# GpSimd's scale products wait for VectorE's nibble unpacking in a gated attention kernel

## The chip, the cores and the metric

The kernel runs on the 8 cores of one Trainium2 chip, every core with the same program on its own tokens. The metric is the device time in microseconds (us) of the slowest core. Each core has TensorE (PE in the profile, with its weight loads as PEld), VectorE (DVE), ScalarE (ACT), GpSimd (POOL) and SyncE (SP, which issues the DMAs here). They run independently and meet only at semaphores.

## What is computed

The reference, cut to what matters:

```python
xn = layernorm(x)                                   # x [4, 1024, 512]
s = causal_alibi_attention(xn)                      # 16 heads of 32, Wqkv, Wo
w_gu = fp4(gate_up_packed) * scales                 # [2816, 512], one scale per 128 inputs
w_down = fp4(down_packed) * scales                  # [512, 1408]
h = silu(xn @ w_gate.T) * (xn @ w_up.T)
y = h @ w_down.T
x = x + s * silu(y / rms(y))
```

The weights of the feed-forward part come as 4-bit codes, eight in a 32-bit word, with a 16-bit scale per group of 128 inputs and output row.

## The kernel before

Each core takes half the query tiles of one sequence (4 tiles of 128 rows) and all its 8 key tiles. A prologue loads and normalises the tokens, forms the values and the first queries and keys, and turns the first four weight pieces. Then a main loop of 66 steps follows: 64 steps are one query tile of one head each (scores, masked maximum, exponent, transposes, product with the values), and between them PE runs the pieces of the feed-forward part, the later queries and keys, and the turning of the 4-bit weights, by a plan made when the program is built. Every engine walks through the same steps in its own program, in its own order, and may run ahead of the others as far as the semaphores let it.

The weights are decoded in 9 batches (k = 0 to 8), six for gate and up, three for down. For a batch

- VectorE (`decode(k, half)`) unpacks the nibbles of up to 16 blocks with integer instructions from SBUF to SBUF: half 0, the even nibbles, is L1033, L1034 and L1041, each adding 1 to `bits`; half 1, the odd ones, is L1038 and L1041, each adding 1 to `bits`, and L1046, which shifts all of it and adds 1 to `codes`. So `bits` stands at 5k + 3 after the even half of batch k, and `codes` at k + 1 after all.
- GpSimd (`lay_scales(k, q)`, q = 0 to 3) writes a quarter of the batch's diagonal matrices: the identity times a scale for each of 4 blocks, one multiplication of 128 x 512 (L548), each adding 1 to `diag_done`. In the trace its output bears the name `x_region`, its inputs `ident` and `scales_in`.
- PE (`turn_weights`, L676) multiplies codes by diagonal matrices, which turns and scales them in one step, once `codes` and `diag_done` say that the batch is there.
- ScalarE copies the turned block out of PSUM. Its low part is then made either by VectorE (L1010) or, for the pieces that are turned in odd steps, by GpSimd (`dec_to_lo`, L533). The next turning of the same PSUM bank waits for VectorE's or ScalarE's read.

Batch 0 and 1 lie in the prologue. Batches 2 to 8 start at steps 2, 6, 12, 16, 28, 33 and 38: VectorE unpacks the even half in that step and the odd half two steps later, GpSimd writes one quarter in each of four steps from it, and the turning begins six or more steps later. In VectorE's program the unpacking comes behind the masked maximum, the low parts of the probabilities and the other reads of its step. GpSimd's queue holds, around the products, the low parts of queries and keys (`qk_to_lo`, L525), of the hidden activations (L574) and of turned weights (L533), and the scaling of a finished head (L557 to L566). GpSimd is not told where VectorE stands: it starts a product when its queue comes to it. VectorE's weight splitting (L999) is another instruction that reads SBUF alone; its instructions L1010, L1064, L1081, L1088 and L1093 read PSUM.

Of the kernel before, what the change touches and what calls it, by code (L numbers as in the profile page):

```python
# [107 lines left out]
def gated_attention_ffn(nc, x, wqkv, colb_t, bv, wo, bo, gu_packed, gu_scales, dn_packed, dn_scales,  # L108
# [118 lines left out]
    with ExitStack() as ctx:  # L227
# [3 lines left out]
        def sem(name):  # L231
            return ctx.enter_context(nc.semaphore(name))
# [106 lines left out]
        bits = sem("bits")  # L339
        codes = sem("codes")  # L340
# [169 lines left out]
        def _(pool):  # L510
# [24 lines left out]
            def lay_scales(k, q):  # L535

                _, _, no, ng = batches[k]
                n = no * ng // 4
                if q == 0:
                    if k < 2:  # L540

                        pool.wait_ge(unit_full, unit["x", NT - 1] + 1)
                        pool.wait_ge(ident16_done, 1)
                        pool.wait_ge(scales_loaded, 32)
                    else:

                        pool.wait_ge(unit_full, unit["dec", first_dec[k - 1] - 1] + 1)
                nc.gpsimd.tensor_tensor(  # L548
                    diag[k % 2][:, q * n * P:(q + 1) * n * P].rearrange("p (b e) -> p b e", b=n),
                    ident16[:, :].unsqueeze(1).broadcast_to([P, n, P]),  # L550
                    scales_in[:, scale_at[k] + q * n:scale_at[k] + (q + 1) * n].unsqueeze(2).broadcast_to([P, n, P]),
                    ALU.mult).then_inc(diag_done, 1)
# [48 lines left out]
            for q in range(4):  # L601
                lay_scales(0, q)
# [3 lines left out]
            qk_to_lo(2)  # L606
            dec_to_lo(1)
            lay_scales(1, 0)
            dec_to_lo(2)
            lay_scales(1, 1)  # L610
            dec_to_lo(3)
            lay_scales(1, 2)
# [650 lines left out]
```

## Time and profile before

| | before |
|---|---|
| time, median of 3 runs | 265.73 us (265.56 to 265.99) |
| time of the profiled execution | 266.23 us |
| span of its slowest core (the trace) | 264.4 us |
| spans of the 8 cores | 262.6 to 264.4 us |
| PE busy | 243.0 us (92%) |
| VectorE busy | 199.4 us (75%) |
| ScalarE busy | 180.7 us (68%) |
| GpSimd busy | 127.8 us (48%) |
| granted TensorE clock, mean per core | 0.984 to 0.994 |

All trace times are from the start of the slowest core's span. "Idle before" is the time that an engine stood still ahead of an instruction, with the instruction that ended it. Ends of matmuls are modelled.

### The profile page before, as it was taken

How to read it: one execution, taken by the hardware profiler on the slowest of the kernel's cores; microseconds unless marked ns; L12 is line 12 of the kernel's file. 1: busy time of each engine (PE TensorE's matmuls, PEld its weight loads, DVE VectorE, ACT ScalarE, POOL GpSimd, SP SyncE). 2: the span in 40 equal slices, each digit the busy share in tenths (PEclk: the TensorE clock that was granted, in tenths of full speed). 3: DMA queues.
4: the chain of work that ended last, by engine and by line, in shares of the span. 5: the costliest groups of instructions: out<-in, count | busy, mean ns of one | idle time of the engine just before them, and what ended most of it. 6: DMA issues, size and time to landing. Idle time of an engine off the chain costs nothing.

```text
span 264.4 us, 5538 instructions; the slowest of 8 cores (262.6 to 264.4 us)
## 1 busy us (share of the span) xinstructions
PE 243.0 (92%) x1931; PEld 143.7 (54%) x1931; DVE 199.4 (75%) x429; ACT 180.7 (68%) x378; POOL 127.8 (48%) x157
## 2 busy tenths in 40 slices
PE   5298989999897979999999998999999999999994
PEld 2134534456564646666666664655666655666541
DVE  4377986677898898877788879797788668777335
ACT  2414357668978778976887986968787679678320
POOL 1012987825668258553162965647131331305783
PEclk9869999999999999999999999999999999999999
DMA  6998501220202020232011120202024210220004
GB/s 161 285 277 171 148 0 48 73 51 11 62 0 60 4 59 5 61 97 60 12 50 32 30 65 0 60 2 60 2 60 171 53 37 24 60 103 0 4 0 159
DMA packets 14763, 17.28 MB, mean 65 GB/s; under 512 B 3088, under 2 KB 9360, under 8 KB 14608
## 3 DMA queue, kind: packets, MB, share of 16 engines
q1 hardware_dynamic: 14736, 16.93, 23.7%
q8 instruction: 16, 0.26, 0.4%
q14 instruction: 11, 0.09, 0.1%
HBM read 9.58 MB, written 1.05 MB: 40 GB/s over the span
## 4 chain that ended last, share of the span: by engine, by line
PE 62%; DVE 14%; ACT 10%; issue 5%; DMA 4%; SPq 2%; POOL 1%; ACTq 0%; DVEq 0%; POOLq 0%
PE work L655 33%; PE pt L647 11%; PE ops L760 5%; DVE pt_sb L1010 4%; DMA h_region<-in_wqkv 3%; PE longs L740 3%; PE pt L676 2%; ACT scores_sb L870 2%; ACT pt_sb L844 2%; PE longs L774 2%; PE work L693 2%; PE shorts L740 1%; DVE xT L1008 1%; DVE scores_sb L1064 1%; PE work L774 1%
## 5 line engine op out<-in xcount | busy, mean ns | idle before, releaser
L1010 DVE SCALAR_TENSOR_TENSOR pt_sb<-pt,pt_sb 128x512 f16<-128x512 f32 (+1 forms) x96 | 54.8, 597 | 27.5 <-ACT pt_sb L844 27.0
L655 PE MATMUL work<-xT,wgu_sb 128*128 128x512 f16 x264 | 64.5, 379 | 0.3 <-POOL wgu_sb L533 0.3
L870 ACT ACTIVATE scores_sb<-scores_sb,mn 128x256 f32<-128x256 f32 (+1 forms) x64 | 52.7, 824 | 2.4 <-DVE mn L1064 2.4
L844 ACT ACTIVATE pt_sb<-pt 128x512 f16<-128x512 f32 (+1 forms) x96 | 46.4, 516 | 10.8 <-PE pt L647 10.6
L647 PE MATMUL pt<-ident,scores_sb 128*128 128x128 f32 x320 | 46.1, 274 | 1.1 <-DVE pt_sb L1010 0.7
L647 PEld LDWEIGHTS pt<-ident,scores_sb 128*128 128x128 f32 x320 | 37.1, 141 | 13.3 <-issue 5.4
L655 PE MATMUL work<-xT,wqkv_sb 128*128 128x512 f16 x144 | 35.1, 379 | 0.8 <-issue 0.6
L655 PEld LDWEIGHTS work<-xT,wgu_sb 128*128 128x128 f16 x264 | 23.6, 98 | 21.7 <-issue 0.8
L548 POOL TENSOR_TENSOR x_region<-ident,scales_in 128x512 f16<-128x512 f16 (+2 forms) x36 | 35.1, 989 | 0.1
L1064 DVE CUSTOM_DVE_ANT_0 scores_sb<-longs,dist 128x1024 f32<-128x1024 f32 (+1 forms) x32 | 34.3, 1073 | 0.0
L574 POOL TENSOR_TENSOR h_region<-th,h_region 128x512 f16<-128x512 f32 x11 | 12.7, 1158 | 40.4 <-ACT h_region L918 40.4
L655 PE MATMUL work<-wqkv_sb,h_region 128*128 128x512 f16 x132 | 31.4, 379 | 0.0
L760 PEld LDWEIGHTS ops<-vals,pt_sb 128*128 128x128 f16 x640 | 27.4, 98 | 4.5
L760 PE MATMUL ops<-vals,pt_sb 128*128 128x64 f16 x640 | 29.1, 193 | 0.0
L525 POOL TENSOR_TENSOR qk_nat<-tf,qk_nat 128x512 f16<-128x512 f32 x12 | 14.5, 1208 | 19.6 <-ACT qk_nat L863 19.6
L655 PE MATMUL work<-wqkv_sb,xT 128*128 128x512 f16 x84 | 19.2, 379 | 1.1 <-DVE xT L1008 1.1
L655 PEld LDWEIGHTS work<-xT,wqkv_sb 128*128 128x128 f16 x144 | 13.0, 98 | 13.3 <-issue 0.8
L676 PE MATMUL pt<-x_region,code_bits 128*128 128x128 f16 x132 | 13.1, 219 | 6.4 <-DVE wgu_sb L1010 4.3
L533 POOL TENSOR_TENSOR wgu_sb<-x_region,wgu_sb 128x512 f16<-128x512 f32 (+1 forms) x14 | 15.5, 1104 | 6.3 <-ACT wgu_sb L886 6.3
L655 PEld LDWEIGHTS work<-wqkv_sb,h_region 128*128 128x128 f16 x132 | 12.0, 98 | 11.6
L1064 DVE CUSTOM_DVE_ANT_0 scores_sb<-shorts,dist 128x256 f32<-128x256 f32 (+1 forms) x32 | 17.5, 546 | 0.1
L740 PE MATMUL longs<-k,q 128*128 128x512 f16 x64 | 17.4, 353 | 0.0
(87 smaller groups left out, 346.8 us busy)
## 6 DMA issues: line engine op xcount, KB each, us to landing
k<-qk_nat SPq DMA_DIRECT2D x64, 64.0 KB, 2.0
h_region<-in_wqkv SPq DMA_DIRECT2D x12, 256.0 KB, 8.7
q<-qk_nat SPq DMA_DIRECT2D x64, 32.0 KB, 1.9
x_region<-in_x SPq DMA_DIRECT2D x3, 512.0 KB, 10.0
x_region<-in_wo SPq DMA_DIRECT2D x1, 1024.0 KB, 6.7
x_region<-in_x SPq DMA_DIRECT2D x1, 1024.0 KB, 7.0
out<-x_region SPq DMA_DIRECT2D x4, 256.0 KB, 2.1
code_region<-in_gu_packed SPq DMA_DIRECT2D x1, 704.0 KB, 8.7
```

Source lines behind the costliest of these rows:

```text
L525: nc.gpsimd.tensor_tensor(qk_nat[:, buf, 1, cols], tf[:, i % 2, :], qk_nat[:, buf, 0, cols], ALU.subtract).then_inc(qk_lo, 1)
L533: nc.gpsimd.tensor_tensor(lo, staged[:, n % 2, 0:dec_width(d)], hi, ALU.subtract).then_inc(dec_lo, 1)
L548: nc.gpsimd.tensor_tensor(diag[k % 2][:, q * n * P:(q + 1) * n * P].rearrange("p (b e) -> p b e", b=n), ident16[:, :].unsqueeze(1).broadca ...
L647: mm = nc.tensor.transpose(pt[u % 2][:, i * P:(i + 1) * P], source(i), ident[:, :])
L655: mm = nc.tensor.matmul(dst, *terms[i], start=(i == 0), stop=(i == n - 1))
L676: mm = nc.tensor.matmul(pt[u % 2][:, b * P:(b + 1) * P], codes_of, diag[k % 2][:, block * P:(block + 1) * P], start=True, stop=True)
L740: mm = nc.tensor.matmul(slots[s % 2][:, c:e], q4[:, h % 2, i * P:(i + 1) * P], k4[:, h % 2, c:e], start=True, stop=True)
L760: mm = nc.tensor.matmul(dst, pt_sb[:, place, c, b * P:(b + 1) * P], vals[:, t, h * 2 * DH:(h + 1) * 2 * DH], start=(t == 0 and c == 0), st ...
L844: nc.scalar.activation(dst, src, ACT.Copy, scale=scale).then_inc(unit_hi, 1)
L870: nc.scalar.activation(scores_of[n], scores_of[n], ACT.Exp, bias=mn[:, s % 4:s % 4 + 1], scale=-1.0, accum_out=sums[:, h % 2, TILE[n]:TILE ...
L1010: nc.vector.scalar_tensor_tensor(out=dst, in0=src, scalar=scale, in1=hi, op0=ALU.mult, op1=ALU.subtract).then_inc(unit_lo, 1)
L1064: nc.vector.tensor_tensor_reduce(scores_of[n], slots[s % 2][:, 0:WIDTH[n]], dist[:, S - WIDTH[n]:S], -SLOPES[s // QT] / QK_SCALE ** 2, 3e3 ...
```

## The change

Four lines are added to `lay_scales`: the first two quarters of a batch wait until `bits` says that VectorE has unpacked that batch's even nibbles, and the last two until `codes` says that it has unpacked all of them.

```diff
                 _, _, no, ng = batches[k]
                 n = no * ng // 4
+                if q < 2:
+                    pool.wait_ge(bits, 5 * k + 3)
+                else:
+                    pool.wait_ge(codes, k + 1)
                 if q == 0:
                     if k < 2:
```

No instruction changes its place in any engine's queue. GpSimd's queue at the end of the prologue's normalisation, from the scaling of the value bias on, in the kernel before, with what each instruction waits for:

```order
L600 TENSOR_SCALAR bv_sb<-bv_sb 128x512 [waits bias_in]
L548 TENSOR_TENSOR x_region<-ident,scales_in 128x512 [waits scales_loaded,ident16_done,unit_full]
L548 TENSOR_TENSOR x_region<-ident,scales_in 128x512 x3
L525 TENSOR_TENSOR qk_nat<-tf,qk_nat 128x512 [waits qk_hi] x2
L533 TENSOR_TENSOR wgu_sb<-x_region,wgu_sb 128x512 [waits dec_hi]
```

The same place in the changed kernel, where the lines stand four later:

```order
L604 TENSOR_SCALAR bv_sb<-bv_sb 128x512 [waits bias_in]
L552 TENSOR_TENSOR x_region<-ident,scales_in 128x512 [waits ident16_done,scales_loaded,unit_full,bits]
L552 TENSOR_TENSOR x_region<-ident,scales_in 128x512 [waits bits]
L552 TENSOR_TENSOR x_region<-ident,scales_in 128x512 [waits codes] x2
L525 TENSOR_TENSOR qk_nat<-tf,qk_nat 128x512 [waits qk_hi] x2
L533 TENSOR_TENSOR wgu_sb<-x_region,wgu_sb 128x512 [waits dec_hi]
```

The four products stand where they stood, and two of them now have a wait on `bits` and two on `codes`; the two `qk_to_lo` behind them are held with them.

## Rows read from the trace of the kernel before

**Rows 1.** The profile page, part 1: busy time of each engine.
```profile
PE 243.0 (92%) x1931; PEld 143.7 (54%) x1931; DVE 199.4 (75%) x429; ACT 180.7 (68%) x378; POOL 127.8 (48%) x157
```

**Rows 2.** Groups by line and form, VectorE: instructions, busy us, mean ns, idle before.
```profile
L1046 DVE TENSOR_SCALAR code_bits<-code_bits 128x512 uint32<-128x512 uint32 x7 | 6.5, 928 | 0.2
```

**Rows 3.** Timeline of VectorE, prologue: start us, us, instruction, [idle before].
```profile
32.28 0.28 DVE L1034 TENSOR_SCALAR code_bits<-code_region 128x256 uint32<-128x256 uint32 x1
32.60 0.42 DVE L1041 SCALAR_TENSOR_TENSOR code_bits<-raised,code_bits 128x256 uint32<-128x256 uint32 x1
...
35.42 0.86 DVE L1038 TENSOR_SCALAR code_bits<-code_region 128x256 uint32<-128x256 uint32 x1
...
42.83 0.43 DVE L1046 TENSOR_SCALAR code_bits<-code_bits 128x512 uint32<-128x512 uint32 x1
...
46.26 1.30 DVE L999 SCALAR_TENSOR_TENSOR wqkv_sb<-h_region,wqkv_sb 128x512 f16<-128x512 f32 x1
```

**Rows 4.** Timeline of GpSimd, prologue.
```profile
33.10 4.08 POOL L548 TENSOR_TENSOR x_region<-ident,scales_in 128x512 f16<-128x512 f16 x4
...
39.73 1.16 POOL L525 TENSOR_TENSOR qk_nat<-tf,qk_nat 128x512 f16<-128x512 f32 x1 [1.26 <-ACT qk_nat L863]
...
43.72 1.16 POOL L525 TENSOR_TENSOR qk_nat<-tf,qk_nat 128x512 f16<-128x512 f32 x1 [1.53 <-ACT qk_nat L863]
```

**Rows 5.** Timeline of PE, prologue: the first turning and the matmuls behind it.
```profile
38.81 0.40 PE L676 MATMUL pt<-x_region,code_bits 128*128 128x128 f16 x4 [0.62 <-DVE code_bits L1046]
39.41 2.76 PE L655 MATMUL work<-xT,wqkv_sb 128*128 128x512 f16 x12 [0.20 <-DVE vals L1081]
```

**Rows 6.** Timeline of VectorE, steps 4 to 8 (batches 2 and 3).
```profile
65.89 1.14 DVE L1041 SCALAR_TENSOR_TENSOR code_bits<-code_region,code_bits 128x256 uint32<-128x256 uint32 x1
...
71.48 1.29 DVE L1010 SCALAR_TENSOR_TENSOR pt_sb<-pt,pt_sb 128x512 f16<-128x512 f32 x2 [1.18 <-ACT pt_sb L844]
...
79.63 1.30 DVE L1046 TENSOR_SCALAR code_bits<-code_bits 128x512 uint32<-128x512 uint32 x1
```

**Rows 7.** Timeline of GpSimd, step 8.
```profile
79.49 1.16 POOL L574 TENSOR_TENSOR h_region<-th,h_region 128x512 f16<-128x512 f32 x1 [1.85 <-ACT h_region L918]
```

**Rows 8.** Timeline of VectorE, step 12 (batch 4, even half).
```profile
92.95 1.12 DVE L1034 TENSOR_SCALAR code_bits<-code_region 128x256 uint32<-128x256 uint32 x1
94.11 1.14 DVE L1041 SCALAR_TENSOR_TENSOR code_bits<-raised,code_bits 128x256 uint32<-128x256 uint32 x1
95.18 0.68 DVE L1010 SCALAR_TENSOR_TENSOR wgu_sb<-pt,wgu_sb 128x512 f16<-128x512 f32 x1
```

**Rows 9.** Timeline of GpSimd, the same place.
```profile
92.84 2.13 POOL L548 TENSOR_TENSOR x_region<-ident,scales_in 128x512 f16<-128x512 f16 x2
```

**Rows 10.** Timeline of PE, step 13.
```profile
96.00 0.38 PE L676 MATMUL pt<-x_region,code_bits 128*128 128x128 f16 x4 [1.47 <-DVE wgu_sb L1010]
```

**Rows 11.** Timeline of ScalarE, step 13.
```profile
96.42 0.60 ACT L883 ACTIVATE x_region<-pt 128x512 f32<-128x512 f32 x1 [1.12 <-PE pt L676]
```

**Rows 12.** Timeline of VectorE, step 35 (batch 7, odd) and step 38 (batch 8).
```profile
162.04 1.27 DVE L1046 TENSOR_SCALAR code_bits<-code_bits 128x512 uint32<-128x512 uint32 x1
...
172.66 0.88 DVE L1034 TENSOR_SCALAR code_bits<-code_region 128x192 uint32<-128x192 uint32 x1
```

**Rows 13.** Timeline of GpSimd, steps 34 and 35, then step 38.
```profile
159.15 2.04 POOL L548 TENSOR_TENSOR x_region<-ident,scales_in 128x512 f16<-128x512 f16 x2
161.78 1.25 POOL L533 TENSOR_TENSOR wqkv_sb<-x_region,wqkv_sb 128x512 f16<-128x512 f32 x1 [0.59 <-ACT wqkv_sb L886]
...
171.79 1.63 POOL L548 TENSOR_TENSOR x_region<-ident,scales_in 128x384 f16<-128x384 f16 x2
```

**Rows 14.** Timeline of PE, steps 36 and 39.
```profile
165.20 0.38 PE L676 MATMUL pt<-x_region,code_bits 128*128 128x128 f16 x4 [1.09 <-DVE pt_sb L1010]
...
175.02 0.85 PE L647 MATMUL pt<-ident,scores_sb 128*128 128x128 f32 x6 [0.30 <-DVE pt_sb L1010]
```

**Rows 15.** Busy time by stretch: core, us, PE, PEld, DVE, ACT, POOL, PEclk, DMA share, GB/s.
```profile
104.00:157.00 53.00, 53.00 (x471) 33.70 (x470) 42.17 (x102) 44.70 (x97) 26.20 (x36) 1.00 0.18 47
```

## The prediction, made before the changed kernel ran

> **What bounds the kernel now.** The first view is the page's part 1: PE is busy for 92% of the span [rows 1], so time can only be won where PE stands still, and what is won there counts in full if PE is the bound behind it. The second is the table by stretch: from 104 to 157 us PE is busy for 53.00 of 53.00 us [rows 15], so a microsecond won before 104 is handed on to the end. The third is the timeline of each engine around the batches. There PE's gaps lie just behind VectorE's unpacking, and the row that ends them is a VectorE instruction of the step: 0.62 us before the first turning [rows 5], 1.47 us before the turning at 96.00 [rows 10], 1.09 and 0.30 us at 165.20 and 175.02 [rows 14].
>
> The unpacking itself has two speeds. Where GpSimd rests, L1034 takes 0.28 us, L1041 0.42 and L1046 0.43 [rows 3]. The seven full-width L1046 average 0.93 us [rows 2], because several took about 1.3 us, and each slow one overlaps a GpSimd instruction: L1034 and L1041 of batch 4 take 1.12 and 1.14 us [rows 8] beside two products that run from 92.84 to 94.97 [rows 9]; L1046 of batch 7 takes 1.27 us [rows 12] beside a `dec_to_lo` at 161.78 [rows 13]. VectorE's instructions that read PSUM do not show it: L1010 right behind takes its 0.68 us [rows 8]. So an unpacking instruction stands still while a GpSimd instruction runs.
>
> The Trainium skill says the same as a rule (SBUF — State Buffer, "Who interferes with whom"): VectorE's second pair of SBUF ports is shared with GpSimd, and the first to start holds it for its whole instruction. By that rule every microsecond of a product that overlaps an unpacking instruction is lost to VectorE; the 1.12 us beside a product agrees.
>
> **The change part by part.** It adds 36 waits on GpSimd and removes nothing; a wait that is already met is costed at nothing. It can only win what VectorE loses to the scale products, not what it loses to GpSimd's other instructions. Place by place:
>
> Batch 0, prologue. The even half ends at 32.60 + 0.42 = 33.02, before the first product starts at 33.10 [rows 3, 4], so two products stay where they are, to about 35.14 (4.08 / 4 = 1.02 us each). The odd half starts at 35.42 [rows 3] and now runs alone: 0.28 + 0.42 + 0.43 and two gaps of about 0.04 (as from 32.56 to 32.60) give 36.6 instead of about 38.75, where PE is let go [rows 5]. Products three and four then run from about 36.7 to 38.7, or 39.1 if the next batch's unpacking stretches them. Before, the turning waited for the codes until 38.81; now it waits for the diagonals until 38.75 to 39.15. The 0.20 us wait behind it, for a VectorE read [rows 5], goes. I take a gain of 0.1 us, between -0.3 and +0.3. GpSimd is 1.5 to 1.9 us late after this; it idled 1.26 + 1.53 us before the next `qk_to_lo` [rows 4], which swallows that, so the DMAs of queries and keys that SP holds for them are not late.
>
> Batch 1 and the batches 5 and 6: nothing to win. What is slow there overlaps `qk_to_lo` and `dec_to_lo`, and where a product waits now (batches 2 and 6, even), GpSimd had nothing to do.
>
> Batch 2, odd half: L1041 takes 1.14 us [rows 6], so 0.72 us come back to VectorE. But VectorE waits 1.18 us for ScalarE right afterwards, at 71.48 [rows 6], and that wait only grows. Gain 0, at most 0.7.
>
> Batch 3: its long one is L1046 at 79.63, 1.30 us [rows 6], beside the low part of the activations at 79.49 [rows 7], which the change doesn't touch. Gain 0.
>
> Batch 4, even half: two products are held until the half is through. L1034 goes from 1.12 to 0.28 and L1041 from 1.14 to 0.42 us: 1.56 us. L1010 at 95.18 [rows 8], on which PE waits 1.47 us [rows 10], comes 1.5 us earlier. PE then starts its turning without that gap, and next ScalarE is late: it had idled 1.12 us for this turning [rows 11] and has no more than that to give. Gain 1.12 us, at most 1.47.
>
> Batch 7, odd half: the third product moves behind `codes`, and the `dec_to_lo` that blocked L1046 stands behind it in the queue. L1046 goes from 1.27 to 0.43: 0.84 us, less than PE's gap of 1.09 [rows 14]. Gain 0.84. The `dec_to_lo` moves from 161.78 [rows 13] to 162.04 + 0.43 + 1.02, about 163.5, 1.7 us late; its readers are PE's down products from step 48 on and ScalarE's reuse of the buffer four steps later, which covers it.
>
> Batch 8, even half: L1034 takes 0.88 us on three quarters of the width [rows 12] beside two products [rows 13], at least 0.60 too much. PE's gap behind it is 0.30 [rows 14]. Gain 0.30.
>
> Sum: 0.1 + 0 + 1.12 + 0.84 + 0.30 = 2.36 us. The profiled execution took 266.23 us, so its like would take 263.9; it lies 0.5 us above the median of the runs, 265.73, from which the forecast is 263.4 us.
>
> **The rivals.**
>
> 1. The order flips elsewhere, a larger gain. In batch 3 the unpacking starts 0.14 us after the GpSimd instruction that stops it (79.63 against 79.49) [rows 6, 7]. If the shifts bring it ahead, it costs 0.43 instead of 1.30 us, another 0.87, and the time is 262.5. For it: the margin is small. Against it: both hang on the same ScalarE instructions, so they move together. The Trainium skill has it (same page and section) that the order of issue decides who is blocked; by that this place is a toss and not a loss for good.
>
> 2. The conflict moves on. A product that now starts behind the unpacking meets the next instruction of VectorE that reads SBUF alone: the weight splitting took 1.30 us in the prologue [rows 3] beside a product, and it stands close behind batch 3's unpacking in steps 7 to 10. One or two such blocks, at most 1.02 us each, would leave a gain of 0.4 to 1.4: 264.4 to 265.3, say 264.9. Against it: only batch 3 has them near, and VectorE has pauses there.
>
> 3. The waits do nothing: the slow instructions are slow for another cause, or PE's gaps are closed by some other engine at once. Then 265.7. Against it stand rows with and without overlap.
>
> 4. Slower: the held queue. GpSimd runs its queue in order, so what stands behind a held product is late too. At two places the lateness is more than the idle time of the one row before the next instruction: 1.9 us in the prologue against 1.26 [rows 4], and 1.7 us at step 35 against 0.59 [rows 13]. If both reached PE in full, through late queries and keys or a late low part, 3.6 us would be lost against 2.3 won: 267.0. It decides from the point where the lost microseconds pass 2.4; below that it only eats into the gain. Against it: the second idle stretch of 1.53 us [rows 4] and the distance of the readers of the `dec_to_lo`.
>
> **How the numbers follow.** Forecast 62%, rival 1 13%, rival 2 13%, rival 3 6%, rival 4 6%. The likeliest time is 263.4. The range takes in rival 1 (262.5) and the upper bounds of batches 2 and 4 on one side, rival 2 up to 265.0 on the other: 262.3 to 265.0; what lies outside is rivals 3 and 4 and the tails of 1 and 2, under 2 in 10. About 0.2%, 0.5 us, is what a measurement of this kernel can tell from no change. Faster by more than that: the forecast, rival 1 and nearly all of rival 2, 86%; within it: rival 3 and a rest of 2, 8%; slower: 6%.
>
> **What would show it.** In the profile after, L1034, L1041 and L1046 of batches 0 (odd), 2 (odd), 4 (even), 7 (odd) and 8 (even) should take 0.25 to 0.43 us, while L1046 of batch 3 stays at about 1.3. The mean of the seven full-width L1046 should fall from 0.93 to about (0.93 x 7 - 2 x 0.84) / 7 = 0.69 us, if those of batches 0 and 7 both lose what batch 7's has too much. PE's gap before the turning of step 13 should be under 0.4 us, and that of step 36 about 0.25. The prologue's first turning should start at about 38.8 to 39.2 and be released by GpSimd. PE should stay busy throughout the stretch that was 104 to 157 us. The forecast is wrong if PE's gaps stay although the unpacking is fast, if the prologue's turnings start later than 39.5, or if new waits on L533 or L525 appear on PE.

## The result

| | before | after |
|---|---|---|
| time | 265.64 us median (265.43 to 265.99) | 263.36 and 262.56 us |
| ratio | | 0.9898, 95% interval 0.9866 to 0.9929 |
| span of the slowest core, profiled execution | 264.4 us | 261.6 us |
| VectorE busy | 199.4 us | 195.6 us |
| PE busy | 243.0 us (92%) | 243.7 us (93%) |
| GpSimd busy | 127.8 us | 127.3 us |

The change makes the kernel 1.0% faster, 2.7 us (1.9 to 3.6); forecast were 2.4. Two other runs of the changed kernel fell under a lower clock on one die and are left out.

### The profile after

Lines from `lay_scales` on stand four later than before: L1038 is the former L1034, L1042 the former L1038, L1045 the former L1041, L1050 the former L1046, L552 the products (L548), L680 the turning (L676). First the page's part 1 of the changed kernel, which answers to [rows 1].

```profile
PE 243.7 (93%) x1931; PEld 144.0 (55%) x1931; DVE 195.6 (75%) x429; ACT 180.3 (69%) x378; POOL 127.3 (49%) x157
```

VectorE's group of the last unpacking instruction after (columns as in [rows 2]).

```profile
L1050 DVE TENSOR_SCALAR code_bits<-code_bits 128x512 uint32<-128x512 uint32 x7 | 4.8, 683 | 0.2
```

Its mean falls from 928 to 683 ns; the prediction had about 690. The timeline of VectorE after shows which of them became fast: batch 0 (odd), batch 1 (even), batch 2 (odd), batch 3, batch 4 (even, then odd), batch 7 (odd), batch 8 (even).

```profile
35.54 0.28 DVE L1042 TENSOR_SCALAR code_bits<-code_region 128x256 uint32<-128x256 uint32 x1
...
36.32 0.43 DVE L1050 TENSOR_SCALAR code_bits<-code_bits 128x512 uint32<-128x512 uint32 x1
...
37.93 1.12 DVE L1038 TENSOR_SCALAR code_bits<-code_region 128x256 uint32<-128x256 uint32 x1
...
65.69 0.42 DVE L1045 SCALAR_TENSOR_TENSOR code_bits<-code_region,code_bits 128x256 uint32<-128x256 uint32 x1
...
71.28 1.29 DVE L1014 SCALAR_TENSOR_TENSOR pt_sb<-pt,pt_sb 128x512 f16<-128x512 f32 x2 [1.89 <-ACT pt_sb L848]
...
74.73 0.80 DVE L1003 SCALAR_TENSOR_TENSOR wqkv_sb<-h_region,wqkv_sb 128x512 f16<-128x512 f32 x1
...
79.50 1.26 DVE L1050 TENSOR_SCALAR code_bits<-code_bits 128x512 uint32<-128x512 uint32 x1
...
92.80 0.28 DVE L1038 TENSOR_SCALAR code_bits<-code_region 128x256 uint32<-128x256 uint32 x1
93.11 0.43 DVE L1045 SCALAR_TENSOR_TENSOR code_bits<-raised,code_bits 128x256 uint32<-128x256 uint32 x1
...
99.48 1.31 DVE L1050 TENSOR_SCALAR code_bits<-code_bits 128x512 uint32<-128x512 uint32 x1
...
160.64 0.43 DVE L1050 TENSOR_SCALAR code_bits<-code_bits 128x512 uint32<-128x512 uint32 x1
...
170.23 0.25 DVE L1038 TENSOR_SCALAR code_bits<-code_region 128x192 uint32<-128x192 uint32 x1
```

Batches 4, 7 and 8 lost their slow instructions ([rows 8, 12]: 1.12, 1.14, 1.27 and 0.88 us). Batch 2 lost its one too, and VectorE's wait for ScalarE behind it grew from 1.18 [rows 6] to 1.89 us. Batch 3's stays, and so does the last one of batch 4. Batch 1 became slower: its L1038 at 37.93 takes 1.12 us, where L1034 took 0.28 at 39.47 before. GpSimd's timeline after, at the same places.

```profile
36.82 2.08 POOL L552 TENSOR_TENSOR x_region<-ident,scales_in 128x512 f16<-128x512 f16 x2 [1.52 <-DVE code_bits L1050]
...
79.28 1.20 POOL L578 TENSOR_TENSOR h_region<-th,h_region 128x512 f16<-128x512 f32 x1 [1.74 <-ACT h_region L922]
...
93.61 2.04 POOL L552 TENSOR_TENSOR x_region<-ident,scales_in 128x512 f16<-128x512 f16 x2 [0.89 <-DVE code_bits L1045]
...
161.14 1.04 POOL L552 TENSOR_TENSOR x_region<-ident,scales_in 128x512 f16<-128x512 f16 x1 [2.35 <-DVE code_bits L1050]
162.14 1.16 POOL L533 TENSOR_TENSOR wqkv_sb<-x_region,wqkv_sb 128x512 f16<-128x512 f32 x1
```

The products now wait, 0.89 us in batch 4 and 2.35 in batch 7, and run in 1.02 to 1.04 us each. PE's timeline after answers to [rows 5, 10, 14].

```profile
39.01 0.38 PE L680 MATMUL pt<-x_region,code_bits 128*128 128x128 f16 x4 [0.70 <-issue]
...
81.51 0.38 PE L680 MATMUL pt<-x_region,code_bits 128*128 128x128 f16 x4 [1.69 <-DVE wgu_sb L1014]
...
94.28 0.38 PE L680 MATMUL pt<-x_region,code_bits 128*128 128x128 f16 x4
...
101.54 0.38 PE L680 MATMUL pt<-x_region,code_bits 128*128 128x128 f16 x4 [0.62 <-DVE wgu_sb L1014]
...
162.96 0.38 PE L680 MATMUL pt<-x_region,code_bits 128*128 128x128 f16 x4 [0.25 <-DVE pt_sb L1014]
```

The gap of 1.47 us before step 13's turning is gone, that of 1.09 at step 36 is 0.25, and the one of 0.30 at step 39 has no row any more. The gaps at 81.51 and 101.54 stand behind the two unpackings that stayed slow.

### Three stretches

What an execution needs before the first unpacking differs between cores and executions by up to 4 us (the first unpacking instruction starts between 29.0 and 33.0 us), more than the change is worth. From that instruction on the eight cores agree. So each profile is cut at three marks (the first unpacking instruction, the first matmul of the gate pieces, a turning late in the main loop), here in the timelines of VectorE and PE of the kernel before.

```profile
32.08 0.28 DVE L1033 TENSOR_SCALAR raised<-code_region 128x256 uint32<-128x256 uint32 x1
```

```profile
51.46 1.89 PE L655 MATMUL work<-xT,wgu_sb 128*128 128x512 f16 x8 [0.31 <-POOL wgu_sb L533]
...
184.30 0.38 PE L676 MATMUL pt<-x_region,code_bits 128*128 128x128 f16 x4 [0.17 <-DVE pt_sb L1010]
```

First unpacking to first gate product: 51.46 - 32.08 = 19.38 us. From there to the turning at 184.30: 132.84. The rest to the span's end: about 80.1. The table has the median of the 8 cores for every kernel, us; the cores lie within 0.07 us of it in the first two stretches (except for `first_late`, 22.60 to 23.00) and within 0.2 in the third.

| kernel | prologue | middle | rest | ratio to before (95% interval) |
|---|---|---|---|---|
| before | 19.38 | 132.82 | 80.12 | |
| after | 19.08 | 130.18 | 80.16 | 0.9898 (0.9866 to 0.9929) |
| `even_only` | 19.44 | 131.03 | 80.17 | 0.9936 (0.9920 to 0.9952) |
| `odd_only` | 19.08 | 132.00 | 80.17 | 0.9946 (0.9930 to 0.9962) |
| `batches_478` | 19.39 | 130.16 | 80.18 | 0.9893 (0.9875 to 0.9911) |
| `other_batches` | 19.07 | 132.86 | 80.23 | 1.0004 (0.9991 to 1.0017) |
| `hold_items` | 19.07 | 128.62 | 80.16 | 0.9826 (0.9813 to 0.9839) |
| `start_together` | 19.38 | 132.09 | 80.16 | 0.9982 (0.9970 to 0.9994) |
| `three_late` | 20.12 | 130.18 | 80.12 | 0.9929 (0.9907 to 0.9952) |
| `first_late` | 22.84 | 130.17 | 80.16 | 1.0057 (1.0042 to 1.0073) |

The change wins 0.30 us in the prologue and 2.64 in the middle, and nothing after.

### The profile page after: what moved, and what is told of

Read it like the earlier page. It is cut to its first block, busy times and chain, and to the rows that moved or that the text cites. A ratio compares the mean times of both kernels' runs of the same rounds, so it can differ in the third digit from the quotient of the medians.

```text
span 261.6 us, 5547 instructions; the slowest of 8 cores (259.3 to 261.6 us)
## 1 busy us (share of the span) xinstructions
PE 243.7 (93%) x1931; PEld 144.0 (55%) x1931; DVE 195.6 (75%) x429; ACT 180.3 (69%) x378; POOL 127.3 (49%) x157
## 4 chain that ended last, share of the span: by engine, by line
PE 69%; ACT 11%; DVE 7%; issue 6%; DMA 3%; POOL 2%; SPq 1%; ACTq 0%; DVEq 0%; POOLq 0%
PE work L659 39%; PE pt L651 11%; PE ops L764 5%; PE longs L744 3%; DMA h_region<-in_wqkv 3%; DVE pt_sb L1014 3%; ACT scores_sb L874 3%; PE pt L680 3%; ACT pt_sb L848 2%; PE work L697 2%; PE longs L778 2%; PE shorts L744 2%; ACT x_region L887 1%; PE work L778 1%; PE shorts L778 1%
## 5 line engine op out<-in xcount | busy, mean ns | idle before, releaser
L552 POOL TENSOR_TENSOR x_region<-ident,scales_in 128x512 f16<-128x512 f16 (+2 forms) x36 | 34.5, 969 | 19.3 <-DVE code_bits L1045 13.4
L1068 DVE CUSTOM_DVE_ANT_0 scores_sb<-longs,dist 128x1024 f32<-128x1024 f32 (+1 forms) x32 | 34.4, 1075 | 0.0
L764 PE MATMUL ops<-vals,pt_sb 128*128 128x64 f16 x640 | 29.1, 193 | 0.0
L525 POOL TENSOR_TENSOR qk_nat<-tf,qk_nat 128x512 f16<-128x512 f32 x12 | 14.6, 1219 | 9.7 <-ACT qk_nat L867 7.6
L1068 DVE CUSTOM_DVE_ANT_0 scores_sb<-shorts,dist 128x256 f32<-128x256 f32 (+1 forms) x32 | 17.5, 548 | 0.1
L533 POOL TENSOR_TENSOR wgu_sb<-x_region,wgu_sb 128x512 f16<-128x512 f32 (+1 forms) x14 | 15.4, 1098 | 3.8 <-ACT wgu_sb L890 3.8
L680 PE MATMUL pt<-x_region,code_bits 128*128 128x128 f16 x132 | 13.0, 218 | 3.7 <-DVE wgu_sb L1014 2.3
```

The source lines that it names most:

```text
L525: nc.gpsimd.tensor_tensor(qk_nat[:, buf, 1, cols], tf[:, i % 2, :], qk_nat[:, buf, 0, cols], ALU.subtract).then_inc(qk_lo, 1)
L533: nc.gpsimd.tensor_tensor(lo, staged[:, n % 2, 0:dec_width(d)], hi, ALU.subtract).then_inc(dec_lo, 1)
L552: nc.gpsimd.tensor_tensor(diag[k % 2][:, q * n * P:(q + 1) * n * P].rearrange("p (b e) -> p b e", b=n), ident16[:, :].unsqueeze(1).broadca ...
L680: mm = nc.tensor.matmul(pt[u % 2][:, b * P:(b + 1) * P], codes_of, diag[k % 2][:, block * P:(block + 1) * P], start=True, stop=True)
L764: mm = nc.tensor.matmul(dst, pt_sb[:, place, c, b * P:(b + 1) * P], vals[:, t, h * 2 * DH:(h + 1) * 2 * DH], start=(t == 0 and c == 0), st ...
L1068: nc.vector.tensor_tensor_reduce(scores_of[n], slots[s % 2][:, 0:WIDTH[n]], dist[:, S - WIDTH[n]:S], -SLOPES[s // QT] / QK_SCALE ** 2, 3e3 ...
```

## The experiments

Two theories stood against each other: by the **place** theory the gain is what PE's gaps behind three unpackings give back; by the **amount** theory it goes with all the time that VectorE gets back.

**The change again**, on the chip of the next three.

> The changed kernel once more, as the measure for the other runs of this chip. Both theories expect the earlier result again: about 1.0% under the kernel before (the kernel before at 265.6 us, this at 262.6 to 263.4).

Measured: 262.96 us, ratio 0.9898 (0.9876 to 0.9919), the same.

**One half of the waits at a time.** `even_only`:

```diff
                 if q < 2:
                     pool.wait_ge(bits, 5 * k + 3)
-                else:
-                    pool.wait_ge(codes, k + 1)
```

> Only the wait of the first two products on the even nibbles is kept. Place theory (the gain is what PE's gaps behind three unpackings give back): batch 4's 1.2 us and batch 8's 0.6 us remain, 1.8 us in all, so 263.8 us where the kernel before takes 265.6; PE's gap before the turning of step 13 stays closed, L1046 of batch 7 stays at about 1.27 us. Rival, the amount theory (the gain goes with all the time that VectorE gets back, wherever it lies): the even halves return about 2.4 of 6.1 us of unpacking, so 40% of 2.7 us, 1.1 us, 264.5 us.

`odd_only`:

```diff
-                if q < 2:
-                    pool.wait_ge(bits, 5 * k + 3)
-                else:
+                if q >= 2:
                     pool.wait_ge(codes, k + 1)
```

> Only the wait of the last two products on all nibbles is kept. Place theory: batch 7's 0.84 us and some 0.2 us of the prologue remain, 1.0 us, so 264.6 us where the kernel before takes 265.6; the gap of about 1.5 us before the turning of step 13 is back. Amount theory: the odd halves return about 3.7 of 6.1 us of unpacking, 60% of 2.7 us, 1.6 us, so 264.0 us. If the two halves don't add up to the whole, the waits act on each other.

Measured: `even_only` 264.14 us, 1.70 us under before (1.3 to 2.1); `odd_only` 264.43, 1.44 us under (1.0 to 1.9). The middle stretch is clearer: 1.79 us won by the even waits, 0.82 by the odd ones, together 2.61 of the whole change's 2.64. VectorE and PE of `even_only` (lines two later than before):

```profile
94.00 0.28 DVE L1036 TENSOR_SCALAR code_bits<-code_region 128x256 uint32<-128x256 uint32 x1
94.32 0.43 DVE L1043 SCALAR_TENSOR_TENSOR code_bits<-raised,code_bits 128x256 uint32<-128x256 uint32 x1
...
161.85 1.27 DVE L1048 TENSOR_SCALAR code_bits<-code_bits 128x512 uint32<-128x512 uint32 x1
```

```profile
165.01 0.38 PE L678 MATMUL pt<-x_region,code_bits 128*128 128x128 f16 x4 [1.09 <-DVE pt_sb L1012]
```

Batch 4 is repaired, batch 7's 1.27 us and PE's 1.09 us stand as before. In `odd_only` it is the other way round, on PE:

```profile
94.67 0.38 PE L678 MATMUL pt<-x_region,code_bits 128*128 128x128 f16 x4 [1.47 <-DVE wgu_sb L1012]
...
163.03 0.38 PE L678 MATMUL pt<-x_region,code_bits 128*128 128x128 f16 x4 [0.25 <-DVE pt_sb L1012]
```

**The waits at three batches, or at all the others.** `batches_478` and `other_batches` put `k in (4, 7, 8)` or `k not in (4, 7, 8)` ahead of both conditions:

```diff
-                if q < 2:
+                if k in (4, 7, 8) and q < 2:
                     pool.wait_ge(bits, 5 * k + 3)
-                else:
+                elif k in (4, 7, 8):
                     pool.wait_ge(codes, k + 1)
```

> The waits stand for the batches 4, 7 and 8 alone. Place theory: nearly the whole gain, 1.2 + 0.84 + 0.6 = 2.6 us, so 263.0 us where the kernel before takes 265.6, though the unpacking of batch 0 and of batch 2 is slow again. Amount theory: these batches return 3.2 of 6.1 us of unpacking, so half of the 2.7 us, 264.2 us.

> The waits stand for all batches but 4, 7 and 8. Place theory: only the prologue's 0.3 us is won, 265.3 us where the kernel before takes 265.6, although L1041 of batch 2 is back at 0.42 us. Amount theory: the batches 0 and 2 return 2.9 of 6.1 us of unpacking, 1.3 us, 264.3 us.

Measured: 263.04 us with the three (2.8 us won, 2.4 to 3.3) and 265.55 us with the six others (nothing: from 0.2 won to 0.5 lost). In the middle stretch the three give 2.66 us and the others -0.04, although L1045 of batch 2 takes 0.42 us there. The amount theory falls.

Its prices in the four expectations leave something out: they count what the held batches get back, 6.1 us, and not that batch 1 became slower by 2.0 us wherever batch 0 is held. Over the whole trace the unpacking rows add up to 29.1 us before and 25.1 after, 4.0 less; `even_only` has 2.3 us less than before, `odd_only` 1.6, `batches_478` 3.1 and `other_batches` 0.8. At 2.7 us of gain for 4.0 us of unpacking the theory gives 1.6, 1.1, 2.1 and 0.6 us. So the two halves do not tell the theories apart by their times, but the last two runs do: 2.1 and 0.6 lie outside their intervals.

The timeline of PE in `other_batches` has the two gaps of before:

```profile
95.13 0.38 PE L680 MATMUL pt<-x_region,code_bits 128*128 128x128 f16 x4 [1.48 <-DVE wgu_sb L1014]
...
164.31 0.38 PE L680 MATMUL pt<-x_region,code_bits 128*128 128x128 f16 x4 [1.09 <-DVE pt_sb L1014]
```

The prologue's 0.31 us shows on all eight cores, but not in the measured time of this kernel; it is smaller than what executions differ by ahead of the first unpacking.

**Holding GpSimd's other instructions too.** `hold_items` adds to the change, in the main loop:

```diff
             for s in range(LAST + 1):
+                if s in bits_at:
+                    k, half = bits_at[s]
+                    if half == 0:
+                        pool.wait_ge(bits, 5 * k + 3)
+                    else:
+                        pool.wait_ge(codes, k + 1)
                 for kind, i in ENDED[s]:
                     item(kind, i)
```

> The changed kernel, and in each step from 2 on with an unpacking GpSimd's low parts of that step (of queries and keys, activations, turned weights) wait for it too. If what is left of PE's gaps comes from unpacking that stands still behind those, L1046 of batches 3 and 4 fall from 1.26 and 1.31 to 0.43 us, PE's gap before the turning of step 9 from 1.69 to 0.85 us and that of step 15 from 0.62 to nothing: 1.4 us more than the change, 261.4 us where the change takes 262.9. Rival: the held low parts come late to ScalarE, SyncE or PE, and the time is 262.9 us or more, with new waits on L525, L533 or L574 in the profile.

Measured: 260.87 us, ratio 0.9826 (0.9813 to 0.9839), 4.6 us under before and some 1.9 under the change; the middle is 1.56 us shorter than after. VectorE, GpSimd and PE of this run (lines ten later than before):

```profile
78.31 0.43 DVE L1056 TENSOR_SCALAR code_bits<-code_bits 128x512 uint32<-128x512 uint32 x1
...
97.47 0.43 DVE L1056 TENSOR_SCALAR code_bits<-code_bits 128x512 uint32<-128x512 uint32 x1
```

```profile
78.81 1.16 POOL L578 TENSOR_TENSOR h_region<-th,h_region 128x512 f16<-128x512 f32 x1 [2.46 <-DVE code_bits L1056]
...
97.97 1.16 POOL L525 TENSOR_TENSOR qk_nat<-tf,qk_nat 128x512 f16<-128x512 f32 x1 [1.17 <-DVE code_bits L1056]
```

```profile
79.48 0.38 PE L686 MATMUL pt<-x_region,code_bits 128*128 128x128 f16 x4 [0.91 <-DVE wgu_sb L1020]
```

The low parts of activations and queries wait for the unpacking, L1056 takes 0.43 us at both places, PE's gap of 1.69 us is 0.91, and the one of 0.62 has no row left. PE waits for no low part that it did not wait for before. This version beats both kernels; once more, on another occasion:

> The kernel with the held low parts once more, beside the kernel before on the same chip: 0.983 of its time again, so 261.0 us where that takes 265.6.

Measured: 261.08 us, ratio 0.9822 (0.9800 to 0.9845).

**Products and unpacking side by side on purpose.** `start_together`, batches 0 and 1 without waits:

```diff
-                if q < 2:
-                    pool.wait_ge(bits, 5 * k + 3)
-                else:
-                    pool.wait_ge(codes, k + 1)
+                if k >= 2 and q < 2:
+                    pool.wait_ge(bits, 5 * k + 1)
+                elif k >= 2:
+                    pool.wait_ge(bits, 5 * k + 4)
```

> From batch 2 on, the first two products wait only until the first of the three instructions of the even half is done, the last two until the first of the odd half is done, so that products and unpacking run side by side on purpose. If unpacking stands still while a product runs, the second and third instruction of each half take 1.1 to 1.3 us in every batch where VectorE comes to it after GpSimd, and the time is 1 to 3 us above the kernel before, 266.6 to 268.6 us where that takes 265.6. If it is the waiting as such that helps, by spreading GpSimd's work, the time stays under 265.6.

Measured: 265.05 us, ratio 0.9982, 0.5 us faster than before and not slower. The expectation was wrong in its count. VectorE, GpSimd and PE at batch 4, and PE behind batch 6:

```profile
92.25 0.28 DVE L1038 TENSOR_SCALAR code_bits<-code_region 128x256 uint32<-128x256 uint32 x1
92.57 1.17 DVE L1045 SCALAR_TENSOR_TENSOR code_bits<-raised,code_bits 128x256 uint32<-128x256 uint32 x1
```

```profile
92.41 2.22 POOL L552 TENSOR_TENSOR x_region<-ident,scales_in 128x512 f16<-128x512 f16 x2 [0.23 <-DVE raised L1037]
```

```profile
94.48 0.38 PE L680 MATMUL pt<-x_region,code_bits 128*128 128x128 f16 x4 [0.65 <-DVE wgu_sb L1014]
...
144.75 0.27 PE L680 MATMUL pt<-x_region,code_bits 128*128 128x128 f16 x2 [0.23 <-DVE pt_sb L1014]
```

The product starts at 92.41, when L1038 has been under way since 92.25; that one keeps its 0.28 us, and only L1045 behind it stands still. So one instruction of a half is lost where two were before, PE's gap is 0.65 us and not 1.47, and the middle is 0.73 us shorter. This run also made new collisions (batches 2 and 6, even half, L1045 at 1.16 us). Behind batch 2 nothing waited for VectorE; behind batch 6 PE waits 0.23 us at 144.75, where the kernel before has no such row, and the way from the turning of step 15 (101.42) to that of step 36 (164.02) is 62.60 us in place of 62.26. All unpacking rows together take 29.4 us, more than the 29.1 before, and the kernel is still faster: by amount it would be slower.

The time alone, under 265.6 us, is what the expectation gave to the rival that the wait as such helps. The runs speak against it: `other_batches`, with waits at six batches, wins nothing in the middle, and at batch 4 of this run the instruction that started first is the fast one. The Trainium skill states it so (SBUF — State Buffer, "Who interferes with whom"): the order of issue decides who blocks. This trace agrees, with 0.28 us for the one ahead of the product and 1.17 for the one behind.

**The price of a held queue.** In `first_late` all four products of batch 0 wait for `codes`, in `three_late` three of them:

```diff
-                if q < 2:
+                if q < 2 and k:                  # first_late
+                if q < (2 if k else 1):          # three_late
                     pool.wait_ge(bits, 5 * k + 3)
```

> The changed kernel, but all four products of batch 0 wait for all of its nibbles, which puts some 2 us of GpSimd's work behind the unpacking in the prologue. If the first turning waits for the last product there (the profile of the change suggests it), the turning starts at about 41.0 instead of 39.0 us and the time is 2.0 us above the change, 264.9 us where that takes 262.9. If the prologue has 2 us to spare at this place, it stays at 262.9.

Measured: 266.88 us, ratio 1.0057 (1.0042 to 1.0073): slower than before, and 4 us above the change, not 2. PE's timeline and a stretch of the table of busy times (columns as in [rows 15]):

```profile
40.41 0.38 PE L680 MATMUL pt<-x_region,code_bits 128*128 128x128 f16 x4 [2.93 <-issue]
40.63 4.44 PE L659 MATMUL work<-xT,wqkv_sb 128*128 128x512 f16 x12
```

```profile
40.40:44.90 4.50, 4.49 (x16) 1.84 (x17) 2.58 (x3) 1.22 (x2) 3.66 (x3) 0.62 0.05 13
```

PE stood still for 2.93 us, and the twelve matmuls behind it took 4.44 us in place of 2.76 [rows 5], at a mean granted clock of 0.62: for most of them the lower level, 1.2 GHz. On the eight cores the gap is 2.93 us each time and the twelve matmuls take 3.90 to 4.44. On the core shown the prologue is 3.9 us longer than after: 2.2 us is the longer gap (2.93 against 0.70), 1.7 the clock. The median of the cores is 3.76 longer.

> The changed kernel, but the last three products of batch 0 (not two, and not four as in the run before) wait for all of its nibbles. The run with four put PE's gap before the first turning at 2.93 us, and the matmuls behind the gap took 4.44 us in place of 2.75 at a granted clock of 0.59 to 0.66, so its price was 2.3 us of gap and 1.7 of clock. With three, the turning comes 1.0 us after that of the change and PE's gap is about 1.8 us. If the clock holds over a gap of that length, the prologue is 1.0 us longer than the change's 19.08 us from the first unpacking to the first gate product, and the time 263.9 us where the change takes 262.9; if it falls as it did after 2.93 us, the stretch is 2.7 us longer and the time 265.6.

Measured: 263.97 us, ratio 0.9929 (0.9907 to 0.9952), prologue 20.12 us, 1.04 longer than after, one product. PE and the table by stretch of this run:

```profile
39.63 0.38 PE L680 MATMUL pt<-x_region,code_bits 128*128 128x128 f16 x4 [1.75 <-issue]
39.85 2.75 PE L659 MATMUL work<-xT,wqkv_sb 128*128 128x512 f16 x12
```

```profile
40.00:43.00 3.00, 3.00 (x19) 1.50 (x17) 2.93 (x3) 1.57 (x3) 3.00 (x3) 1.00 0.00 0
```

After a gap of 1.75 us the clock stayed at 1.00 and the twelve matmuls took 2.75 us. So a third held product is paid in full in the prologue.

## Why the prediction was right, and where its sizes were off

- **What bounds the kernel** was read rightly: VectorE's freed time counts only where PE's next turning hangs on it. `batches_478` and `other_batches` show it. What was won by batch 4 was handed on: after the change PE is busy for 53.00 of 53.00 us from 102.5 to 155.5.
- **The two speeds of the unpacking** hold, but two rows were misread. At 32.28 and 32.60 GpSimd did not rest: it was at the scaling of the value bias, from 31.21 to 33.03 (GpSimd's timeline before):

```profile
31.21 1.82 POOL L600 TENSOR_SCALAR bv_sb<-bv_sb 128x512 f32<-128x512 f32 x1
```

Three unpacking instructions ran beside it at full speed, so not every GpSimd instruction stops them; the traces show it of the products and of the low parts (L525, L533, L574). By the rule that the prediction cites from the Trainium skill (SBUF — State Buffer, "Who interferes with whom"), L600, which began first, would have held them; the rows show that it did not, and why stays open. Clear of GpSimd, which is idle for 8.12 us up to 62.44, batch 2 takes the same 0.29 and 0.42 us at 59.17 and 59.49. And L1010 at 95.18 starts behind the end of the products at 94.97, so it shows nothing of the reads from PSUM. After the change such a read does stand beside products: L1068 at 94.05, within the products from 93.61, takes 0.68 us, as L1064 did at 95.78 before with no product beside it.

- **Batch 4**, term 1.12 us: from the first gate product to the turning at 102.94 (before) and 101.54 (after) is 51.48 and 50.27 us, 1.21 won. ScalarE took over as the limit as forecast; its copy behind step 13's turning has no idle time any more. The 0.09 us above its listed idle time of 1.12 is an overlap of its rows: the copy starts at 95.01, before the instruction ahead of it ends at 94.54 + 0.59 = 95.13.
- **Batch 7**, term 0.84: to the turnings at 165.20 and 162.96 it is 113.74 and 111.69, 2.05 won, 0.84 after the 1.21. The `dec_to_lo` behind the held product starts at 162.14, and nobody's wait for it shows.
- **Batch 8**, term 0.30, was mis-sized: 2.64 - 2.05 leaves 0.6. The term took PE's listed idle time at 175.02 as the whole gap, but that is counted from modelled ends of matmuls; starts and ends of VectorE were the better measure, L1034 alone gave back 0.63 us (0.88 to 0.25). `even_only` shows the split: up to the turning at 165.01 (112.54 us behind its first gate product at 52.47) it wins 1.20 us, over the whole middle 1.79, so batch 8 is 0.59 of it. `odd_only` wins 0.84 up to 163.03 (112.90 behind 50.13) and 0.82 in the whole, so batch 8's odd half gives nothing.
- **Batch 0**, term 0.1 between -0.3 and 0.3: it was 0.30, for the same reason. The matmul behind the first turning started 0.60 us after it before (39.41 - 38.81), where 0.22 is enough without a wait; the term had counted only the listed 0.20. The turning itself starts 6.73 us after the first unpacking before and 6.81 after, as forecast. Its row says `issue` and not GpSimd, but it starts 0.10 to 0.11 us behind the end of the last product here (38.90), in `three_late` (39.53) and in `first_late` (40.31), so GpSimd lets it go.
- **Batches 2, 3, 5 and 6**, term 0: the middle of `other_batches` is that of before. **Batch 1**, in the prologue, was not left as it was: VectorE now comes to it while the held products run, and its six instructions take 6.06 us in place of 4.04. They end 11.07 us after the first unpacking, 11.18 before, so VectorE lost there nearly all that batch 0 had given back, and PE did not wait for it.
- **The rivals.** The flip of order in batch 3 didn't come: L1050 started 0.22 us behind the activations' low part (79.50 against 79.28). `hold_items` forces it and wins. The conflict did move on, to batch 1 and to a weight splitting (L1003, 0.80 us at 74.73, where L999 took 0.67), but cost PE nothing that shows; the price set for that rival is a tenth off (2.36 less one or two times 1.02 leaves 1.3 or 0.3, not 1.4 or 0.4). The held queue was free where the change puts it; `three_late` shows that one more product would have been paid with 1.04 us.

The forecast of 263.4 stands against 262.96 in the run on the next chip, and 2.36 us of gain against 2.7 (1.9 to 3.6) measured and 2.94 in the stretches; the missing part is the terms of batches 0 and 8.

## What to carry to other kernels

When two engines slow each other down, look for the places where the slowed one is waited for and hold the other there: three batches of nine gave the whole gain of the middle here, and holding GpSimd's low parts in the main loop too gave another 1.6 us. A wait cost nothing here as long as the queue behind it had idle time, and its full length where a matmul waited for the last product. Cost a gap from the starts of the instructions around it, not from listed idle time behind modelled ends.

## What was not expected

Behind a gap of 2.93 us on PE the granted clock of the following 4.5 us was 0.62 in the mean and then back at 1.00; behind a gap of 1.75 us at the same place it stayed at 1.00. Two products held longer, 2 us, thereby cost nearly 4. And the cores repeat a stretch between two marks to within 0.07 us, so a few tenths can be read from one profile where the measured time, with its varying start, can't show them.
